# A two-block transformer kernel: the norm's statistics a chunk further ahead, plain gathers, the second block's first rows inside the second attention, and two transfers reordered

## The diff under test

- First norm: `x_moments` runs three chunks ahead instead of two, at the end of a chunk's turn on DVE; the shift of chunk `c + 2` stands between the two low halves of chunk `c`; the shift of chunk 0 stands inside the statistics of chunk 1. POOL's 128x2048 `affine_select` moves behind the powers. SP stores the first two normalized chunks ahead of the small loads.
- Gathers: all use `slot_i` directly; the copy to `icol`, its wait and the semaphore step are gone.
- First rows of chunks 0 and 1: beside the second attention. DVE does POOL's two products itself, in row tiles (`gated_row`), and so the additions and the statistics of chunk 0, one piece in every even step from step 24 on (`ROWS_AT`), twenty in all. The statistics of chunk 1 stand ahead of the last evacuation, the last `combine` behind it. The attention's rows go to `reg_e` instead of `xin`. SP's loads of the parts and of `x` stand between the tiles (`pieces`).
- PE: the Gram matrix in two parts of 24 and 72 matmuls, in two banks, with the transposes of chunk 0 between them. ACT: `norm_x1(0)` directly behind the last sigmoid, the gelu table loaded by a dummy activation, `norm_x1(1)` ahead of ff.
- SP: `load2(0, 0)` ahead of the last ff store, behind the landing of the store of chunk 6 and the queries of chunk 6.
- The last bank chunk is evacuated, added and stored in two halves.

The diff, cut to its core:

```diff
+            for c in range(2):
+                rows_away(c)
             sp.wait_ge(consts, 1)
...
+            pieces = {2 * YR: first_parts, 3 * YR: lambda: load_x(0, 0), 4 * YR: lambda: load_parts(1, 1),
+                      5 * YR: lambda: load_x(1, 1), 6 * YR: lambda: x1_out(0)}
...
             def combined(c, i, g, more):
                 if isinstance(c, int) and c == TT - 2:
-                    first_x(0)
+                    next_x(2)
+                    x1_out(1)
...
+            sp.wait_ge(ff_mix.stored[0], ff_mix.st(NCH // 2))
+            sp.wait_ge(q4["qs"], at(NCH - 2))
+            load2(0, 0)
             ff_store(NCH - 1, 1, None, None)
             for i in range(2):
                 sp.wait_ge(q4_st[i], XN0 + 16 * (NCH // 2))
             gate(sp, end_mix(ff_mix))
-            load2(0, 0)
...
+            def out_halves(c, i):
+                for h in range(2):
+                    sp.wait_ge(bk_mix.evac_done, at(bk_mix.ch(c)) + h)
+                    sp.dma_start(out_c[c][:, 2 * h:2 * h + 2, :], fbuf[i][:, 2 * h:2 * h + 2, :]
+                                 ).then_inc(bk_mix.stored[i], 16)
...
             def gather(c):
                 pool.wait_ge(cb_step, TOPK * (c - YR + 1) + CR)
-                if c % 2:
-                    for k in range(TOPK):
-                        gather_row(c, k)
-                    return
-                pool.tensor_copy(icol[:, c % 4, :], slot_i[:, :, c]).then_inc(col_made, 1)
...
+                    gather_row(c, k)
...
-            gated(0)
             row_powers(0)
-            gated(1)
             row_powers(1)
             gated(2)
...
+            gram_part([m for m in range(NB // P) if m % KN < 2], True, False)
             pe.wait_ge(late_out, len(late))
             for b in range(2):
                 turn_x(0, b, s_bank[2 + b])
+            gram_part([m for m in range(NB // P) if m % KN >= 2], False, True).then_inc(gram_mm, 1)
...
+            act.wait_ge(at_mix[1].stored[0], at_mix[1].st(S // CW // 2))
             norm_x1(0)
-            act.wait_ge(gram_mm, 1)
-            copy(gram[0][:, :, :], a_bank[0][:, :]....
+            store_rows(1, S // CW - 1, 1)
             for b in range(2):
                 rows_hi(0, b, s_bank[2 + b])
+            sigmoid_step(S // CW, 2)
+            act.activation(thr[:, 0:1], onesf[:, 0:1], ACT.Gelu)
+            act.wait_ge(at_mix[1].stored[1], at_mix[1].st(S // CW // 2))
+            norm_x1(1)
+            act.wait_ge(gram_mm, 1)
+            copy(gram[0][:, :, :], gram_ps, GRAM_S / (K_S * K_S), gram_hi)
...
             x_moments(0)
-            x_moments(1)
-            shifts(0, 0, ln, 2)
+            x_moments(1, lambda: shifts(0, 0, ln, 2))
+            shifts(1, 1, ln, 2)
+            x_moments(2)
             for c in range(NCH):
...
                 for b in range(2):
                     low_of(c, i, b, s_bank[2 * i:2 * i + 2], xT, X_S, ln["hi"], ln["lo"])
+                    if b == 0 and c < NCH - 2:
+                        shifts(c + 2, i, ln, 2)
...
+                if c < NCH - 3:
+                    x_moments(c + 3)
...
+            first_rows = ([lambda m=m: gated_row(0, m) for m in range(G4)] +
+                          [lambda m=m: add_up(0, [m]) for m in range(G4)] +
+                          [lambda m=m: row_stats(0, [m]) for m in range(G4)] +
+                          [lambda m=m: gated_row(1, m) for m in range(G4)] +
+                          [lambda m=m: add_up(1, [m]) for m in range(G4)])
+            ROWS_AT = {S // P + 8 + 2 * n: n for n in range(len(first_rows))}
...
+                    if n == 11:
+                        row_moments2(0)
+                    elif n == 18:
+                        shifts(0, 0, q4)
...
+            shifts(1, 1, q4)
+            combine(S // CW - 1, S // P - 1)
+            for b in range(2):
+                rows_lo2(0, b, s_bank[2 + b])
+            experts_silu(TT - 1, (TT - 1) % 2)
```

215 lines of the change are left out of this document (113 added, 102 removed).

## The computation

```python
x = L0_attn_x
xn = _layernorm(x, axis=-1)
s = _L0_attn_ref(xn, ...)      # q,k,v projections, norm of q and k over all 256, sigmoid(q k^T/16 - log S) v, Wo, layerscale
g = _silu(_L0_ffn_ref(xn, ...))# 16 routed experts, top 4 of 2 groups, plus a shared expert
x = x + s * g
xn = _layernorm(x, axis=-1)
s = _L1_attn_ref(xn, k, v)     # 2048-row bank: scores/norm(scores)*sqrt(n), gelu, times v
g = _silu(_L1_ffn_ref(xn, ...))# ternary W1 (1024x256), gelu, ternary W2
x = x + s * g
```

## Where the time went without the edit

| what | us |
|---|---|
| three runs, median (lowest to highest) | 1285.53 (1285.45 to 1286.0) |
| the profiled execution, whole | 1290.11 |
| its span, first to last instruction | 1288.3 |
| PE busy within the span | 1226.3 (95%) |
| DVE / ACT / POOL busy | 892.1 / 555.7 / 441.4 |
| mean granted TensorE clock | 0.982 of full |

### Profiler output for the unedited kernel

The page is one execution under the profiler, slowest core; times in us unless marked ns, Lnnn a source line. Parts: engine busy times, 40 slices in busy tenths (PEclk is TensorE's granted clock), DMA queues, the critical chain, the costliest instruction groups (busy, mean ns, idle before and its releaser), DMA issues.

```text
span 1288.3 us, 26740 instructions
## 1 busy us (share of the span) xinstructions
PE 1226.3 (95%) x8985; PEld 873.9 (68%) x8986; DVE 892.1 (69%) x1891; ACT 555.7 (43%) x1043; POOL 441.4 (34%) x407
## 2 busy tenths in 40 slices
PE   4889999999899999999999997999989999999998
PEld 4546667767688888866666665777756666666665
DVE  7798867565467666668889886999745455545554
ACT  5533643333266666656433333666632222222221
POOL 3232777776408450045777762331000000000000
PEclk8899999999999999999999998999989999999999
DMA  8798323333288666521455558442020111101100
GB/s 283 228 385 332 106 99 107 119 125 117 87 269 253 177 190 193 172 90 54 144 155 161 175 170 271 125 137 82 34 83 13 37 50 50 47 2 49 49 18 17
DMA packets 134047, 169.23 MB, mean 131 GB/s; under 512 B 12181, under 2 KB 121898, under 8 KB 131658
## 3 DMA queue, kind: packets, MB, share of 16 engines
q1 hardware_dynamic: 117370, 130.21, 31.0%
q0 software_dynamic: 12368, 33.70, 8.2%
q10 hardware_dynamic: 4224, 4.19, 1.0%
HBM read 84.18 MB, written 83.89 MB: 130 GB/s over the span
## 4 chain that ended last, share of the span: by engine, by line
PE 76%; issue 8%; POOL 8%; DVE 5%; ACT 2%; DMA 1%; DVEq 0%; SPq 0%; POOLq 0%; ACTq 0%
PE bank L1179 26%; PE sums L1226 24%; PE bank L1105 7%; PE sums L1115 4%; PE sums L1193 3%; POOL reg_e L820 3%; PE bank L1085 2%; POOL reg_e L835 2%; PE bank L1022 2%; PE sums L1351 2%; PE sums L1038 1%; POOL xg_d L797 1%; PE sums L1028 1%; PE sums L1057 1%; PE bank L1148 1%
## 5 line engine op out<-in xcount | busy, mean ns | idle before, releaser
L2056 DVE TENSOR_SCALAR reg_w<-reg_w 128x512 f16<-128x512 f32 x320 | 149.8, 468 | 224.5 <-ACT reg_w L1569 223.0
L1226 PE MATMUL sums<-reg_v,reg_w 128*128 128x256 f16 x2304 | 285.2, 274 | 4.1 <-DVE reg_w L1743 4.1
L1226 PEld LDWEIGHTS sums<-reg_v,reg_w 128*128 128x128 f16 x2304 | 226.7, 98 | 72.0 <-DVE reg_w L1743 4.5
L1743 DVE SCALAR_TENSOR_TENSOR reg_w<-reg_w 128x512 f16<-128x512 f32 x320 | 223.1, 697 | 11.0
L1179 PE MATMUL bank<-reg_qk,kbT 128*128 128x512 f16 (+1 forms) x768 | 188.0, 381 | 0.0
L1179 PE MATMUL bank<-reg_qk 128*128 128x512 f16 (+1 forms) x768 | 186.7, 379 | 0.0
L1569 ACT ACTIVATE reg_w<-bank 128x512 f32<-128x512 f32 x128 | 76.5, 597 | 252.2 <-PE bank L1179 245.9
L1569 ACT ACTIVATE reg_w<-bank,nlogs 128x512 f32<-128x512 f32 x128 | 88.0, 688 | 178.2 <-PE bank L1179 174.5
L815 POOL DMA_INDIRECT xg_d<-xr,icol x108 | 115.1, 1066 | 48.4 <-issue 26.4
L1179 PEld LDWEIGHTS bank<-reg_qk,kbT 128*128 128x128 f16 x768 | 75.5, 98 | 64.0 <-issue 1.1
L1179 PEld LDWEIGHTS bank<-reg_qk 128*128 128x128 f16 x768 | 74.6, 98 | 62.7
(11 more groups left out here) (239 smaller groups left out, 1805.1 us busy)
## 6 DMA issues: line engine op xcount, KB each, us to landing
xg_d<-kbT SPq DMA_DIRECT2D x18, 1024.0 KB, 5.3
xin<-xg_d SPq DMA_DIRECT2D x72, 256.0 KB, 2.8
yg_d<-xr SPq DMA_DIRECT2D x72, 256.0 KB, 2.2
reg_qk<-in_L_attn_x_dram SPq DMA_DIRECT2D x8, 512.0 KB, 8.6
sh_d<-xin SPq DMA_DIRECT2D x16, 256.0 KB, 3.1
xr<-xn_d SPq DMA_DIRECT2D x32, 128.0 KB, 2.2
reg_e<-sh_d SPq DMA_DIRECT2D x32, 128.0 KB, 2.6
moe_d<-reg_e SPq DMA_DIRECT2D x32, 128.0 KB
```

The source lines that it names most:

```text
L1226: mm = pe.matmul(a_bank[2 * i + q // 2][:, (q % 2) * D:(q % 2 + 1) * D], part[:, j % 4, q * P:(q + 1) * P], m.second(y, j), start=(j == 0 ...
L1743: ins = dve.scalar_tensor_tensor(out=out_ap, in0=in_ap, scalar=scale, in1=hi_ap, op0=ALU.mult, op1=ALU.subtract)
L2056: dve.tensor_scalar(ah[:, j % 4, :], att[:, j % 2, :], m.split, None, ALU.mult).then_inc(m.hi_done, 1)
```

## A guess before measuring

The prediction took PE as the bound, busy 1226.3 of 1288.3 us. Its terms, 2.5 - 1.5 + 3.9 + 8.7 + 7.1 + 1.3 = 22.0 us, came off the median 1285.5 to give 1263.5 us, range 1258 to about 1271.

## Timing with the edit

Faster: a run takes 1.6% less time than it did.

| | median of 4 runs | profiled execution | its span |
|---|---|---|---|
| before | 1285.58 us (1285.45 to 1286.0) | 1290.11 us | 1288.3 us |
| after | 1265.12 us (1264.63 to 1265.72) | 1265.47 us | 1263.6 us |

The ratio is 0.9835 (95% interval 0.9821 to 0.9848, that is 19.5 to 23.0 us less): 20.5 us less, where 22.0 had been forecast, and 1265.1 us for the forecast 1263.5. The two profiled executions differ by 24.7 us of span, so one of them isn't typical; the experiments tell which.

The account below looks back on a forecast made before the run.

Parts of the forecast that it names:

- The sum: Whole kernel: the gains and losses of all places added up, 22.0 us less.
- First norm, 2.5: First norm: chunk shifts come earlier with the period hardly changed, and the head start is carried on; 2.5 us gained.
- Second attention, -1.5 + 3.9: Second attention: 1.5 us lost at two chunk boundaries on DVE, 3.9 gained as the stall at the end goes.
- The unpaused gathers: POOL, second attention: worth nothing on PE's path by themselves, but chunk 0's power comes ahead of step 60's shift.
- Handover, 8.7: Attention's end to ff's second pass: 15.1 us instead of 23.8, 8.7 us gained.
- its own signs of being wrong: Clock below 1 in the second attention, a gather delaying step 60's shift, or a rest of PE before ff.
- Bank, 7.1: Bank's first chunk, loaded earlier: PE's wait of 4.06 us and 3.0 us of low clock go, 7.1 us gained.
- Last rows, 1.3: End of the kernel: last rows in two halves, with an earlier, smaller final store; 1.3 us gained.
- DVE as the bound: Rival, second attention: DVE at 95% busy brings long boundary waits and low clock, 6 us more, 1269.5; chance 0.17.
- The norm's head start: Rival, 48 to 125 us: first norm's gain is lost where DMAs and DVE are nearly full, 1266; chance 0.09.
- The load came early: Rival, bank: the load waits for something late on SP and the 7.1 us stay, 1270.6; chance 0.05.
- No piece was held by a gather: Rival, second attention: gathers hold each new DVE piece, 1.44 us apiece, slower than before at 1290.5; chance 0.03.

Follow-up runs that it names:

- bank_only: The kernel before with only the load of the bank's first chunk moved ahead of ff's last store: 1279.78 us, ratio 0.9950.
- gathers_paused: The changed kernel with the gathers as before, the column of every second tile copied first and waited for: 1268.29 us, ratio 0.9875.
- product_late: The changed kernel with POOL's product for chunk 2 moved behind the last combined tile on DVE: 1265.47 us, ratio 0.9842.
- norm_only: The kernel before with the first norm's edits alone: 1283.67 us, ratio 0.9987.
- gram_first: The changed kernel with ACT's copy of the Gram matrix ahead of its normalization of chunk 1: 1264.44 us, ratio 0.9841.
- both_late: The changed kernel with POOL's chunk 2 product behind the last combined tile and the bank's rows loaded behind the last attention rows' landing: 1264.71 us, ratio 0.9835.
- parts_late: both_late with chunk 3's two parts (1 MB) also loaded behind the landing of the last attention rows: 1263.85 us, ratio 0.9830.
- bank_rows_late: The changed kernel with SP's load of the bank's 2 MB of rows behind the landing of the last attention rows: 1265.86 us, ratio 0.9843.

## Afterwards

### Why the prediction was right, and where it wasn't

**The sum** came to 22.0; the same terms read from the stages of the traces are 2.5 + 2.9 + 8.3 + 7.1 + 1.15 = 21.95. The medians differ by 20.5, with an interval of 19.5 to 23.0 that takes in both. So the 1.5 us between may be noise; they would also fit the clock's place at 46 us (1.7 between before and `bank_only`), if before mostly hasn't the late fall and after mostly has. That is open.

**The profiled execution as the base.** The sum was rightly taken off the median and not off 1290.1: 4.3 us of that execution came from a late scatter. But the prediction didn't look for what made the difference, and at 346.91 a row with a wait of 2.84 us stood in plain sight. The same execution also had the good place of the clock at 46 us. A list of PE's waits over the whole span would have found the first.

**First norm, 2.5.** The offset is right (48.41 to 45.88) and is carried on. Its parts aren't, and that the total fits to the tenth is luck: the shift of chunk 2 came 2.3 us earlier and not 2.8, at 15.30 and not near 14.7, because the statistics of chunk 2 waited 0.71 us for their rows from DMA, which the prediction hadn't asked about; and the 0.3 us set against it for `biasz` weren't paid. The wait for POOL in each period (0.62, foreseen 0.55) did take the place of ACT's. `affine_select` held `biasz` for 2.05 us and not 0.3, and it cost nothing on the path; `ve` freed of it was worth up to 0.9 of the 1.0, and in the profiled execution, which waited for the rows, 0.2.

**Second attention, -1.5 + 3.9.** 173.21 to 170.32 is 2.9, for 2.4. PE's waits at the chunk boundaries rose by 1.1 us (1.6 for 0.5), and the stall at the end went, 3.9: 2.8 in all, and the boundaries are the term that was put too high (1.5 for 1.1). DVE came to 91% from 620 to 760 us, not to 95 or 96, and its waits for ACT there fell from 11.6 to 8.1 us: the new pieces took part of that slack. The unpaused gathers are "worth nothing on PE's path by itself" but worth 3.2 us through the power behind them, as both the prediction and `gathers_paused` say.

**The rule on the shared port** (the Trainium skill, SBUF — State Buffer, "SBUF: two separate sides"): its first half agrees again (3.33 us instead of 1.29 beside POOL's product, 1.29 with the product late). Its second half, the descriptors that aren't written, the page states for DVE operations in a 2-port performance mode and not for pieces with two inputs. In the runs the gathers kept their length beside 16 more two-input pieces, 1.024 us against 1.021, as this group of the profile's page after shows, and 1.027 beside 32.
```profile
L844 POOL DMA_INDIRECT reg_e<-yg_d,slot_i x128 | 131.0, 1024 | 46.5 <-issue 34.1
```

**Handover, 8.7.** Measured 8.3. Gram matrix and transposes took 11.35 us and not 11.9. The step that failed is what follows, 4.1 us for 3.2: "ff's first four matmuls 0.9, gelu 0.7, split 1.1, hand-overs 0.5" left out that ACT has a normalization of 2.07 us ahead of gelu which waits for a landing. The landing that the prediction names is another, one that DVE asks for at T + 13; that of the last attention rows, for which ACT asked at T + 9.4 and which came at T + 10.9, stands nowhere in it. So one of its own signs of being wrong came, a rest of PE at the start of ff (1.35 us). That the sum of the handover is off by 0.4 only is owed to the faster Gram matrix. The hold by POOL's product was named and was there; taking it away alone gained nothing (`product_late`).

**Bank, 7.1,** measured 7.06. **Last rows, 1.3,** measured 1.15.

**Rivals.** DVE as the bound didn't come (94% busy cost 1.4 us). The norm's head start wasn't lost: `norm_only` has 2.6 us of it at 343 us. What the changed kernel's profiled execution gave back, some 1.5 us, went to the clock, as in `bank_only` without the new norm, and not to full DMA engines. The load came early. No piece was held by a gather.

### What to carry to other kernels

Read the profiled execution against its median before building on it: what it has above the median is somewhere, here in one wait of 2.84 us where two loosely paced chains met. Work moved beside a nearly full engine can cost much less than its own length (1.4 us for 6.7 here), so measure the room by doing the moved work twice. When a store is waited for, look first at who waits and whether it must (here for a buffer), then count what was issued ahead of it on any queue: issuing it 2 us earlier gave nothing until 1 MB of loads that nobody needed yet went behind it.

### What the runs showed of the hardware

Where the clock falls near the end of the first norm changes between traces whose code up to there is the same: over by 44 us, or at 46 to 50 us on large matmuls, a difference of 1.3 to 1.7 us. Each kernel has one trace, so this isn't shown for two executions of one kernel.

After waits of nearly the same length PE's clock did not always fall: 2.08 us (`product_late`, clock 1.00, ff stage 145.66) against 2.01 and 2.23 us (`gram_first`, `both_late`), each followed by a clock of 0.50 and an ff stage 1.6 or 1.7 us longer.

A 512 KB store landed 4.6 (`parts_late`), 4.7 (`gathers_paused`), 5.3 (`bank_rows_late`), 5.7 (after), 8.5 (`product_late`) and 8.7 us (`both_late`) behind its issue, with no change in its own form. Between the last and the first of these, 1 MB of loads went from ahead of it to behind it, with the engines full (up to 385 GB/s). In the others the loads stayed ahead of it and differ in how early: the first of the 2 MB was issued 3.9 us before the store where it took 8.5 or 8.7 us, 5.9 us before where it took 5.3 or 5.7, 6.6 us before where it took 4.7.

The last of the scatters, which wait for loads of rows and POOL's own copies alone, started anywhere from 330.75 to 335.36 us with the new norm, and at 338.30 and 340.81 with the old one, whose first attention ends 0.8 to 2.5 us later than after's.
